# A bias product padded from 64 to 128 rows of the TensorE array, in a graph layer with layer norm

**Trace summary.** One profiled execution on the slowest core, in us unless ns is written; L12 is line 12 of the kernel. 1 busy time (PEld: TensorE's weight loads), 2 busy tenths in 40 slices (PEclk: granted clock), 3 DMA queues, 4 the chain that ended last, 5 costly groups with the idle time before them and its releaser, 6 DMA issues.

```text
span 285.4 us, 4952 instructions
## 1 busy us (share of the span) xinstructions
PE 274.8 (96%) x1378; PEld 238.7 (84%) x1378; DVE 207.1 (73%) x694; ACT 142.6 (50%) x297; POOL 0.2 (0%) x4
## 2 busy tenths in 40 slices
PE   7899999999999999999999999999999999999980
PEld 5768898888889888988988898898889889888960
DVE  2869777877777786877778777777868777787774
ACT  3443555546445554644555464455546445554542
POOL 0000000000000000000000000000000000000000
PEclk9999999999999999999999999999999999999996
DMA  6934030615425061432606143250624326030306
GB/s 197 358 100 149 1 110 1 194 66 149 110 84 173 0 189 68 147 110 83 174 0 195 62 147 110 88 169 0 180 77 147 110 86 172 0 110 3 110 1 224
DMA packets 27030, 31.81 MB, mean 111 GB/s; under 512 B 1030, under 2 KB 26891, under 8 KB 27019
## 3 DMA queue, kind: packets, MB, share of 16 engines
q1 hardware_dynamic: 27018, 31.67, 35.8%
HBM read 19.09 MB, written 12.58 MB: 111 GB/s over the span
## 4 chain that ended last, share of the span: by engine, by line
PE 93%; DVE 2%; DMA 2%; SPq 1%; issue 1%; ACT 0%; ACTq 0%
PE bank L374 74%; PE bank L418 8%; PE bank L387 5%; PE bank L389 4%; DMA w_self<-WselfT 2%; PE bank L411 1%; DVE stats L793 0%; SPq L297 0%; PE bank L453 0%; PE bank L455 0%; ACT y_out L533 0%; DVE t_sum L785 0%; PE bank L454 0%; ACT self_hi L521 0%; DVE odd_scratch L763 0%
## 5 line engine op out<-in xcount | busy, mean ns | idle before, releaser
L515 ACT CAST x_hi<-x_in 128x384 fp32r<-128x384 f32 x64 | 32.8, 512 | 108.2 <-PE bank L418 106.5
L785 DVE SCALAR_TENSOR_TENSOR t_sum<-bank,inv_deg,s_sb 128x384 f32<-128x384 f32 x64 | 39.5, 617 | 52.2 <-PE bank L389 49.9
L374 PE MATMUL bank<-nb_hi,x_hi 128*128 128x384 f32 x192 | 51.0, 373 | 0.0
L533 ACT ACTIVATE y_out<-t_sum,shift,rstd 128x384 f32<-128x384 f32 x63 | 44.4, 710 | 5.3 <-DVE shift L827 3.4
L374 PE MATMUL bank<-self_hi,x_hi 128*128 128x384 f32 x192 | 44.5, 338 | 1.1 <-ACT self_hi L521 1.1
L374 PE MATMUL bank<-self_lo,x_hi 128*128 128x384 f32 x192 | 44.1, 337 | 0.0
L374 PE MATMUL bank<-nb_lo,x_hi 128*128 128x384 f32 x192 | 43.9, 337 | 0.0
L374 PE MATMUL bank<-self_hi,x_lo 128*128 128x384 f32 x192 | 43.7, 336 | 0.0
L374 PE MATMUL bank<-nb_hi,x_lo 128*128 128x384 f32 x192 | 43.7, 336 | 0.0
L691 DVE TENSOR_TENSOR x_lo<-x_in,x_hi 128x384 fp32r<-128x384 f32 x64 | 35.5, 555 | 9.9 <-ACT x_hi L515 9.5
L374 PEld LDWEIGHTS bank<-nb_hi,x_hi 128*128 128x128 f32 x192 | 30.7, 188 | 12.1 <-issue 11.7
(11 more groups left out here) (62 smaller groups left out, 193.5 us busy)
## 6 DMA issues: line engine op xcount, KB each, us to landing
x_in<-x_t SPq DMA_DIRECT2D x15, 768.0 KB, 4.5
out<-y_out SPq DMA_DIRECT2D x15, 768.0 KB, 3.9
adj_in<-adj SPq DMA_DIRECT2D x16, 256.0 KB, 4.3
out<-y_out SPq DMA_DIRECT2D x4, 192.0 KB, 2.7
w_self<-WselfT SPq DMA_DIRECT2D x3, 192.0 KB, 3.7
w_adj<-WadjT SPq DMA_DIRECT2D x3, 192.0 KB, 4.0
w_rev<-WrevT SPq DMA_DIRECT2D x3, 192.0 KB, 4.8
rel<-rel_weights SPq DMA_DIRECT2D x1, 424.0 KB
```

Of the source, the lines that this page charges most:

```text
L374: last = nc.tensor.matmul(bank[:, 0:H], lhs[slot][:, c * N:(c + 1) * N], rhs[:, c, :], start=(n == 0 and c == 0), stop=(closed and n == le ...
L515: nc.scalar.copy(x_hi[of.slot][:, :], x_in[of.gslot][:, of.j, :]).then_inc(x_hi_done, 1)
L533: nc.scalar.activation(y_out[done.gslot][:, done.j, :], t_sum[done.gslot][:, done.j, :], ACT.Identity, bias=shift[done.gslot][:, done.j:do ...
L785: nc.vector.scalar_tensor_tensor(out=t_sum[of.gslot][:, of.j, :], in0=ps_c[of.slot][:, 0:H], scalar=inv_deg[of.gslot][:, of.j:of.j + 1], i ...
```

**Timings so far.**

| what | before |
|---|---|
| time, median of 3 runs (lowest to highest) | 287.19 us (286.95 to 287.38) |
| span of the profiled execution | 285.4 us |
| TensorE (PE) busy | 274.8 us, 96% |
| weight loads (PEld) busy | 238.7 us, 84% |
| VectorE (DVE) busy | 207.1 us, 73% |
| ScalarE (ACT) busy | 142.6 us, 50% |
| chain that ended last | PE 93%, DVE 2%, DMA 2% |
| mean granted clock of TensorE | 0.991 |
| bias product, x64: matmul, weight load (medians) | 435 ns, 183 ns |

**Reference program.**

```python
ctx = jnp.matmul(adj, hs @ Wadj.T + badj) / deg_c[..., None]
ctx = ctx + jnp.matmul(radj, hs @ Wrev.T + brev) / rdeg_c[..., None]
ctx = ctx + hs @ Wself.T + bself
agg = jnp.einsum('bij,bijr->bir', adj, E[rels])
rel = agg @ Wr.T + br * deg[..., None]
...
ragg = jnp.einsum('bij,bijr->bir', radj, E[rr])
rel = rel + ragg @ Wrr.T + brr * rdeg[..., None]
x = _layernorm(x + ctx + rel, axis=-1)
```

**Change tried.**

`KB`, the number of partitions of the bias operands, goes from 64 to 128. The selector, the limits in the constant table, `e_sel`, `bias_all`, `bias_rhs` and `factors` grow with it; the new rows are zero. The making of `bias_rhs` gets a third instruction for the rows from 64 on, and the wait for it counts to three.

```diff
-KB = 64
+KB = 128
...
-                    wait(pe, bias_ready, 2)
+                    wait(pe, bias_ready, 3)
...
-                nc.vector.tensor_tensor(bias_rhs[LOW:KB, :], ps_c[1][LOW:KB, 0:H], bias_all[LOW:KB, :].bitcast(fp32),
-                                        ALU.subtract).then_inc(bias_ready, 1)
+                nc.vector.tensor_tensor(bias_rhs[LOW:2 * LOW, :], ps_c[1][LOW:2 * LOW, 0:H],
+                                        bias_all[LOW:2 * LOW, :].bitcast(fp32), ALU.subtract).then_inc(bias_ready, 1)
+                nc.vector.tensor_copy(bias_rhs[2 * LOW:KB, :], bias_all[2 * LOW:KB, :].bitcast(fp32)).then_inc(bias_ready, 1)
```

**Outcome.** Faster: a run takes 8.4% less time than it did.

| what | before | after |
|---|---|---|
| time, median (lowest to highest) | 287.07 us (286.70 to 287.38) | 263.57 us (263.23 to 263.73) |
| ratio, 95% interval | | 0.9165 (0.9125 to 0.9205) |
| span of the profiled execution | 285.4 us | 261.9 us |
| PE busy | 274.8 us, 96% | 250.3 us, 96% |
| PEld busy | 238.7 us, 84% | 241.1 us, 92% |

The account below looks back on a forecast made before the run. The prediction took TensorE, busy for 96% of the span, to bound the kernel. It took 62 x 0.40 = 24.8 us off and added 0.4 us: 287.2 - 24.4 = 262.8 us, predicted as 263 us, range 260 to 270.

Parts of the forecast that it names:

- the array's row shape no longer changes: At the 64-row bias product among 128-row matmuls: with 128 rows, loads again go under the running matmul, 24.8 us less.
- The reading of the rhythm: Around the bias product, matmul starts lie 0.09, 0.20 and 0.11 us too far apart: 0.40 us in each step.
- the last 0.11 us: The three products behind the bias product take 0.63 us, not 0.52; if that stays, about 269.6 us.
- The rival that the idle time belongs to the end of the step: Idle comes from step boundary and issue order: nothing saved, start costs 0.4 us, 287.6 us; chance of within 0.2%: 0.03.
- That zero rows cost no TensorE time: In the bias product, columns streamed stay the same, so the extra zero rows add no TensorE time.
- That the next engine has room: VectorE, busy 73%, still fits its 207.1 us of work in the shorter span, at about 80%.
- The sum: Whole kernel: 62 x 0.40 = 24.8 us less, 0.4 us more at the start, from 287.2 to 262.8 us.
- an added copy at the start: Once, ahead of the first bias product, another copy of about 0.35 us; the sum counts 0.4 us more.

**Why the prediction was right, and where a term was off.**

- **Main cause: the array's row shape no longer changes.** Before, each step (one graph) had one bias product of 64 rows among matmuls of 128 rows. The shape changed there and back, and at each change the weight load was not laid under the running matmul: the load for the bias product began at 147.39 us, together with the product itself, where after the change it begins one matmul ahead (147.03 us for a product at 147.20). Per step this took 0.39 us, over 61 steps 23.84 us; the start and the tail gave back 0.40 us, which leaves 23.44 us between the two traces and 23.5 us between the medians. Four runs show the cause. With all the padding kept but the product on rows 0 to 63 alone, the time was 287.43 us, as before the change (287.37). With 96 rows it was 263.81 us, as with 128. Two 64-row products back to back took 298.20 us, 10.8 us more than before, about the price of streaming alone (64 x 0.174 = 11.1 us). The same two products apart took 323.87 us, because the shape then changed four times per step and not twice.
- The Trainium skill, TensorEngine Tiling (Array Packing), section Key Properties, says that changing the tiling mode, unlike changing the tile, drains TensorE. The traces agree in so far as each change stops the stream, for about 0.20 us (0.39 us for the pair); that the array empties is not seen in them. The Trainium skill, on the same page, section Tiling Modes, lists row tiles of 128, 64 and 32 rows; that 96 rows ran like 128, and 64 did not, agrees with it.
- **The reading of the rhythm** was right. Starts of neighbouring matmuls lie 0.174 us apart, and the prediction added up the three places around the bias product where they lay further apart (0.09, 0.20 and 0.11 us more) to 0.40 us per step. All three vanished: the bias product now starts 0.52 us after the start of the three products ahead of it, the next matmul 0.17 us later, and those three products take 0.53 us. It had kept open that the last 0.11 us might stay, for about 269.6 us; it did not stay. It is a part of the same price: with two 64-row products back to back, the second one too started 0.10 us late.
- **The rival that the idle time belongs to the end of the step**, and not to the row shape, would have left the time at 287.6 us; it fell. The changed kernel, with the bias product at the same place in the step, took 263.57 us, and a 64-row product put into the middle of the step cost 0.40 us per step there too.
- **That zero rows cost no TensorE time** was right, for up to half of the array. The weight load of the bias product took 188 ns with 96 or 128 rows and 183 ns with 64, and the next matmul followed at 0.17 to 0.18 us.
- **That the next engine has room** was right. VectorE's work stayed about the same (206.3 us, 207.1 before) and now fills 79% of the span; TensorE's weight loads fill 92%, and TensorE, 91% of the chain that ended last, still sets the pace. The granted clock in the mean was 0.991 before and 0.992 after.
- **The sizes were a little off.** The sum had 62 steps of 0.40 us, less 0.4 us for an added copy at the start: 24.4 us. The trace gives 61 steps of 0.39 us, 23.84 us. The copy took 0.36 us, but the regular steps started only 0.10 us later, as the first regular bias product is itself no longer late. Another 0.30 us was lost in the tail, behind the last bias product, where VectorE and the last store set the end; the sum did not have it. That the two losses together come to the 0.4 us of the sum is luck. The forecast of 263 us was 0.6 us low.

**What to carry to other kernels.**

Look at the distances between the starts of neighbouring matmuls, not at their lengths: a weight load that stays idle around one odd matmul, again and again, with nothing in the profile that it waits for ("issue"), is a sign that this matmul breaks the stream. Where a small product stands among 128-row matmuls, pad it with zero rows if the operands are free to grow (to 96 rows served as well as to 128 here; no number between 64 and 96 was run), or gather small products of one shape side by side so that the shape changes less often: two 64-row products side by side took 298.20 us, the same two apart 323.87 us. For matmuls of 384 columns at the full clock, as here, it is worth the number of changes times about 0.20 us, as long as TensorE sets the pace.

**What was not expected.**

A change of shape is paid in two parts, about 0.1 us ahead of the first matmul of the new shape and about 0.1 us between the first and the second. So the stretched distance behind the first matmul of the shape that comes back, 0.28 us and not 0.17, must be counted too. The prediction had left open whether it would stay.
